# Cross-attention with a mixture of experts: the order of steps around the ends of passes, and work shared with ScalarE

**Profiler page.** How to read it: one execution, slowest core, us unless ns; L and a number is a source line. 1 busy time by engine, 2 the same in 40 slices (tenths; PEclk the granted TensorE clock), 3 DMA queues, 4 the chain that set the end, 5 groups by cost and what they waited for, 6 DMA issues and landing times. The chain is left out here.

```text
span 1324.1 us, 21782 instructions
## 1 busy us (share of the span) xinstructions
PE 1160.5 (88%) x7861; PEld 1016.8 (77%) x7861; DVE 941.8 (71%) x2263; ACT 805.9 (61%) x1392; POOL 348.4 (26%) x319
## 2 busy tenths in 40 slices
PE   2839984898998997997997979799999999999996
PEld 1537763677676775885875867799999999999996
DVE  6765659677686686595694545488888888888883
ACT  3315532554554564453564425399999999999994
POOL 7102132041131221221320202023333333333333
PEclk8859885999998998998998989899999999999998
DMA  5000000110010010010000103578888888888882
GB/s 184 32 17 17 16 33 32 32 64 33 19 47 33 29 37 32 33 33 32 33 17 17 41 1 113 160 228 236 232 219 219 223 234 237 236 226 221 219 223 25
DMA packets 141690, 136.16 MB, mean 103 GB/s; under 512 B 48598, under 2 KB 127584, under 8 KB 141584
## 3 DMA queue, kind: packets, MB, share of 16 engines
q1 hardware_dynamic: 122948, 111.68, 26.7%
q0 software_dynamic: 14304, 18.75, 8.5%
q10 hardware_dynamic: 4332, 4.34, 0.9%
HBM read 109.42 MB, written 25.33 MB: 102 GB/s over the span
## 5 line engine op out<-in xcount | busy, mean ns | idle before, releaser
L1328 DVE TENSOR_TENSOR wlo<-big,whi 128x512 fp32r<-128x512 f32 x312 | 220.1, 717 | 21.5 <-ACT whi L1281 14.3
L569 ACT ACTIVATE shared_hraw<-bank,b1s 128x512 f32<-128x512 f32 x128 | 88.0, 688 | 196.4 <-PE bank L1091 196.2
L1281 ACT CAST whi<-big 128x512 fp32r<-128x512 f32 x312 | 191.1, 615 | 5.4 <-PEq L414 5.1
L1253 PE MATMUL bank<-xhi,whi 128*128 128x256 f32 x624 | 175.7, 282 | 6.7 <-DVE xlo L1342 5.1
L1231 PE MATMUL bank<-whi,hhi 128*128 128x256 f32 x624 | 178.3, 286 | 0.0
L1231 PE MATMUL bank<-whi,hlo 128*128 128x256 f32 x624 | 174.6, 280 | 0.0
L1253 PE MATMUL bank<-xlo,whi 128*128 128x256 f32 x624 | 174.6, 280 | 0.0
L1231 PE MATMUL bank<-wlo,hhi 128*128 128x256 f32 x624 | 174.6, 280 | 0.0
L1253 PE MATMUL bank<-xhi,wlo 128*128 128x256 f32 x624 | 174.6, 280 | 0.0
L1074 PE MATMUL bank<-whs,shared_hhi 128*128 128x256 f32 x512 | 150.0, 293 | 27.4 <-DVE shared_hlo L811 27.4
L811 DVE TENSOR_TENSOR shared_hlo<-shared_hraw,shared_hhi 128x512 fp32r<-128x512 f32 x128 | 89.3, 703 | 117.1 <-ACT shared_hhi L572 115.1
(11 more groups left out here) (274 smaller groups left out, 2691.6 us busy)
## 6 DMA issues: line engine op xcount, KB each, us to landing
big<-in_L_ffn_W_r_dram SPq DMA_DIRECT2D x78, 1024.0 KB, 7.2
qcT<-sorted_tokens SPq DMA_DIRECT2D x39, 260.0 KB, 2.9
xb<-in_x_dram SPq DMA_DIRECT2D x8, 512.0 KB, 4.5
cb<-in_ctx_dram SPq DMA_DIRECT2D x8, 512.0 KB, 3.6
xr<-in_x_dram SPq DMA_DIRECT2D x8, 512.0 KB, 3.6
out_dram<-base ACTq DMA_DIRECT2D x8, 512.0 KB, 2.9
sorted_tokens<-chunk SPq DMA_DIRECT2D x9, 260.0 KB
out_dram<-yt,token POOLq DMA_INDIRECT x78, 4.0
```

Source lines behind the costliest of these rows:

```text
L569: nc.scalar.activation(hraw[:, k % NHB, :], up_bank[k % 2][:, :], ACT.Gelu, bias=b1s[:, k // M, k % M:k % M + 1]).then_inc(gelu_done, 1)
L1253: last = nc.tensor.matmul(ub[:, 0:T], w[i][:, wsl], x_[i][:, k, :], start=k == 0 and t == 0, stop=k == KD - 1 and t == 2)
L1281: nc.scalar.copy(whi[i][:, psl], raw[i][:, psl]).then_inc(t_whi, 1)
L1328: nc.vector.tensor_tensor(wlo[i][:, psl], raw[i][:, psl], whi[i][:, psl].bitcast(fp32), ALU.subtract).then_inc(t_wlo, 1)
```

**Starting point.**

| | before |
|---|---|
| time, median of 3 runs | 1325.37 us |
| time of the profiled execution | 1325.87 us |
| span in its profile | 1324.1 us |
| TensorE busy (PE) | 1160.5 us, 88% |
| its weight loads, which overlap it (PEld) | 1016.8 us, 77% |
| VectorE busy (DVE) | 941.8 us, 71% |
| ScalarE busy (ACT) | 805.9 us, 61% |
| GpSimd busy (POOL) | 348.4 us, 26% |
| mean granted TensorE clock | 0.933 |

**Reference program.**

```python
# per batch; q = layernorm(x), k = v = context
ig = (concat(q, k, v) @ igate_w.T + igate_b).T
fg = (concat(q, k, v) @ fgate_w.T + fgate_b).T
cs = cumsum(log_sigmoid(fg), axis=1)
log_D = where(tril, cs[:, :, None] - cs[:, None, :], -inf) + ig[:, None, :]
D_mat = exp(log_D - max(log_D, axis=-1))
C = (q_h @ k_h.T / sqrt(32)) * D_mat
h = C / (max(abs(C.sum(-1)), exp(-max_log_D)) + eps) @ v_h
x = x + layernorm(h) * ln_scale
# all rows
u = layernorm(x)
shared = sum over 2 experts of gelu(rmsnorm(u) * g_s @ W1_s + b1_s) @ W2_s + b2_s
routed = sum over the 2 best of 8 experts, weighted, of the same with W1_r, W2_r
x = x + u + shared + routed
```

**Patch.** The strings get new orders and new letters. `front` has two more steps: `M` stands between the transposes and the gates, and `c` holds the second half of the split into bf16 parts. `L` does the last unit's second product of the previous batch and `Y` its `finish` (the addition of `base` and the store); both now lie in the next pass, behind `S 0`. The `front` of the second batch (`g`) moves from `FIRST` into `START`, and in `FIRST` the units lie between the other letters. Score block `1` stands ahead of the routing step `A`. ScalarE makes the first rounding (`head16`), the copy into `exp_lhs` and the selected rows of heads 4 to 7; VectorE keeps those of heads 0 to 3. TensorE waits for both before the exponent products. The second context load is issued earlier in the loading engine's order. (Declarations of semaphores and the lines that pass the new functions along are cut.)

```diff
...
@@ -341,16 +342,17 @@
         base_ready = sem("base_ready")
         up_done, gelu_done, hhi_ready, hlo_ready, unit_done, fin_ready = (
             sem(n) for n in ("up_done", "gelu_done", "hhi_ready", "hlo_ready", "unit_done", "fin_ready"))
-        OWN_FRONT, OWN_BACK, OWN_ROUTE = 25, 38, 23
+        OWN_FRONT, OWN_BACK, OWN_ROUTE = 24, 38, 23
+        EH = NH // 2
         U = NS * M
         NW = (J - 1) * (J - 1) * NH
 
 
 
-        START = "f f f w w w f f w w f S w w w 0 w w 0 w w 1 w w 1 w 2 w 2 3 3 T T T V V V W h u X u".split()
-        FIRST = "g g U U g U U g U g U U U g U U S 0 U 0 A 1 U 1 Q F 2 U F 2 B P 3 U 3 D G T E T T R V V V R W X C".split()
-        ORDER = "S 0 H 0 U A 1 U F 1 U Q 2 U F 2 B U P 3 U 3 D U G T E U T U Z T U Z R V U V U V U R U W U X C U".split()
-        ORDER_6 = "S 0 H 0 U A 1 U 1 U Q 2 U 2 B U P 3 U 3 D U T E U T T U V U V V U W U X U U U U".split()
+        START = "f f f f w w w f f w w f f S w w w 0 w w 0 w w 1 w w g 1 w 2 w g 2 3 3 g T T T V V g g V W h g u g u X g".split()
+        FIRST = "S 0 U 0 1 A U 1 F U Q 2 U F 2 B U P 3 U 3 D G M T E U T U T R V U V U V U R U W U X C U c".split()
+        ORDER = "S 0 L H Y 0 U 1 A U 1 F U Q 2 U F 2 B U P 3 U 3 D U G M T E U T U Z T U Z R V U V U V U R U W U X C U c".split()
+        ORDER_6 = "S 0 L H Y 0 U 1 A U 1 U Q 2 U 2 B U P 3 U 3 D U T E U T T U V U V V U W U X U U U U".split()
         assert ORDER.count("U") == U and ORDER_6.count("U") == U and FIRST.count("U") + START.count("u") == U and START.count("w") == PIECES
         att_bank, up_bank, down_bank = psum[0:4], psum[4:6], psum[6:8]
@@ -377,6 +379,10 @@
                         k += 1
                     elif step == "H":
                         parts["hand_over"](b)
+                    elif step == "L":
+                        parts["late"](b - 1)
+                    elif step == "Y":
+                        parts["finish"](b - 1)
                     elif step == "P":
                         parts["base"](b)
                     elif step in "AQBDE" or step == "Z" and b == B - 1:
...
@@ -395,8 +401,8 @@
                         if b + 1 not in backs:
                             backs[b + 1] = parts["back"](b + 1)
                         next(backs[b + 1])
-                if b >= 0:
-                    parts["finish"](b)
+            parts["late"](B - 1)
+            parts["finish"](B - 1)
 
         class Steps:
@@ -434,14 +440,16 @@
                 load(xb, x_v, 1, s_x)
                 sp.wait_ge(s_wls, 1)
                 sp.dma_start(slots_w[PIECES - 1], w_piece(PIECES - 1)).then_inc(s_wlast, 16)
+                sp.wait_ge(state_done, 1)
+                load(cb, c_v, 1, s_c)
                 sp.wait_ge(s_wls, PIECES - 1)
                 load(xr, x_v, 0, s_xr)
                 for b in range(1, B):
                     if b > 1:
                         sp.wait_ge(q_ready, b)
                         load(xb, x_v, b, s_x)
-                    sp.wait_ge(state_done, b)
-                    load(cb, c_v, b, s_c)
+                        sp.wait_ge(state_done, b)
+                        load(cb, c_v, b, s_c)
                     sp.wait_ge(x1_ready, b)
                     load(xr, x_v, b, s_xr)
                 sp.wait_ge(s_zero, 1)
@@ -521,6 +529,7 @@
                         nc.scalar.copy(qcT[:, :, j * P:(j + 1) * P],
                                        att_bank[j][:, :].rearrange("p (k s) -> p k s", s=P)).then_inc(qcT_ready, 1)
                     yield
+                    yield
                     sc.wait_ge(gates_done, b + 1)
                     if b == 0:
                         sc.wait_ge(s_gate, 16 * GATE_LOADS)
@@ -532,8 +541,20 @@
                     own.end()
                     yield
                     yield
+                    sc.wait_ge(rows_ready, b + 1)
+                    nc.scalar.copy(head16, rows[0:KE, :]).then_inc(head_ready, 1)
                     sc.wait_ge(earg_ready, b + 1)
                     nc.scalar.activation(eexp[:, :], earg[:, :], ACT.Exp).then_inc(eexp_ready, 1)
+                    yield
+                    sc.wait_ge(rest_ready, b + 1)
+                    nc.scalar.copy(exp_lhs[FG:KE, :], rest[FG:KE, 1, :])
+                    sc.wait_ge(low_ready, b + 1)
+                    if b == 0:
+                        sc.wait_ge(s_const, 6)
+                    for h in range(EH, NH):
+                        last = nc.scalar.activation(exp_rhs[0:HR, :, h, :], low16[0:HR, :].rearrange("p (j s) -> p j s", s=P),
+                                                    ACT.Copy, scale=negsel[:, h:h + 1])
+                    last.then_inc(exp_act, 1)
                     yield
 
                 def back(b):
...
@@ -710,16 +732,18 @@
 
                     ts(earg[:, 0:NW], earg[:, 0:NW], 0.0, None, ALU.min).then_inc(earg_ready, 1)
 
-                    own.done(nc.vector.tensor_copy(head16, rows[0:KE, :]))
+                    dve.wait_ge(head_ready, b + 1)
                     own.done(stt(rest[:, 0, :], head16, take_one[:, :], rows[0:KE, :], ALU.mult, ALU.add))
                     own.done(nc.vector.tensor_copy(tail16, rest[:, 0, :]))
+                    yield
                     own.done(stt(rest[:, 1, :], tail16, take_two[:, :], rest[:, 0, :], ALU.mult, ALU.add))
-                    nc.vector.tensor_copy(exp_lhs[FG:KE, :], rest[FG:KE, 1, :])
+                    dve.sem_inc(rest_ready, 1)
                     own.done(nc.vector.tensor_copy(low16[0:HR, :], rest[0:HR, 1, :]))
+                    dve.sem_inc(low_ready, 1)
                     low = low16[0:HR, :].rearrange("p (j s) -> p j s", s=P)
                     if b == 0:
                         dve.wait_ge(s_const, 6)
-                    for h in range(NH):
+                    for h in range(EH):
                         last = ts(exp_rhs[0:HR, :, h, :], low, negsel[:, h:h + 1], None, ALU.mult)
                     last.then_inc(lhs_ready, 1)
                     own.end()
...
@@ -956,11 +980,10 @@
 
                     pe.wait_ge(q_ready, b + 1)
                     pe.wait_ge(s_c, 16 * b + 16)
-                    if b > 0:
+                    if b == 1:
+                        pe.wait_ge(hn_ready, J - 1)
+                    if b > 1:
                         pe.wait_ge(hn_ready, J * b)
-                    if b == 1:
-                        pe.wait_ge(logit_read, 1)
-                    if b > 1:
                         pe.wait_ge(gT_ready, b - 1)
                     for j in range(J):
                         for k in range(KD):
@@ -1024,6 +1049,7 @@
                         last.then_inc(score_done, 1)
 
                     pe.wait_ge(lhs_ready, b + 1)
+                    pe.wait_ge(exp_act, b + 1)
                     if b == 0:
                         pe.wait_ge(s_const, 6)
                         scores(0)
@@ -1067,6 +1093,8 @@
                 def second(b, k):
 
                     pe.wait_ge(hlo_ready, U * b + k + 1)
+                    if b > 0 and k == 0:
+                        pe.wait_ge(fin_ready, b)
                     e, m = k // M, k % M
                     wsl = slice(WN + m * D, WN + (m + 1) * D)
                     for j in range(J):
@@ -1094,8 +1122,10 @@
                     if k >= LAG:
                         second(b, k - LAG)
                     if k == U - 1:
-                        for late in range(U - LAG, U):
-                            second(b, late)
+                        second(b, U - 2)
+
+                def late(b):
+                    second(b, U - 1)
 
                 def route(b):
                     yield
...
```

More of the change, by code:

```diff
@@ L329, in xattn_moe_kernel @@
         chain_f, chain_t = sem("chain_f"), sem("chain_t")
+        head_ready, rest_ready, low_ready, exp_act = (sem(n) for n in ("head_ready", "rest_ready", "low_ready", "exp_act"))
         own_act = sem("own_act")
@@ L387, in passes @@
                         parts["idle"]()
-                    elif step in "FGRCfg":
+                    elif step in "FGMRCcfg":
                         f = 0 if step == "f" else 1 if step == "g" else b + 2
@@ L610, in _ @@
                 passes(sc, {"front": front, "back": back, "unit": unit, "hand_over": hand_over, "split": split, "idle": lambda: None,
-                            "base": lambda b: None, "finish": finish, "route": route})
+                            "base": lambda b: None, "finish": finish, "late": lambda b: None, "route": route})
             @block.vector
@@ L946, in _ @@
                 passes(dve, {"front": front, "back": back, "unit": unit, "hand_over": hand_over, "split": split, "idle": lambda: None,
-                             "base": to_add, "finish": finish, "route": route})
+                             "base": to_add, "finish": finish, "late": lambda b: None, "route": route})
             @block.tensor
@@ L1141, in _ @@
                 passes(pe, {"split": lambda n: None, "idle": idle, "front": front, "back": back, "unit": unit, "hand_over": lambda b: None,
```

(2 more changed lines are left out.)

**Estimate beforehand.** TensorE was taken to bound the kernel up to about 850 us whenever it has work; closing its holes (30 + 8 + 15 = 53 us) off 1325 us gave about 1272 us, 8 in 10 between 1252 and 1297 us.

**Outcome.** The kernel now needs 6.4% less time.

The kernel after takes 1241.9 us (median of 4, 1241.27 to 1242.17) against 1325.36 us before: 83.5 us less, a ratio of 0.9364 with a 95% interval of 0.9343 to 0.9386. The forecast was 1272 us with a range of 1252 to 1297 us, so the direction was right and the size was too small.

The account below looks back on a forecast made before the run.

Parts of the forecast that it names:

- the ends of passes: Last unit's low part before the operand chain's second half, last second product later: 6 us back at each of five ends, 30 us.
- the first pass: Units spread between the steps, second batch's front moved into the prologue: 15 us net, after VectorE pays some back.
- the waits inside passes: Waits for the weighted scores, 24.4 us in 13 times; score block 1 ahead of the routing step: perhaps 8 us more.
- the 4.83 us wait: TensorE idle before the last unit's second product, as VectorE made its low part only after the chain of exponent operands.
- one wait of 14.9 us for the normalised rows: First pass: TensorE spent its units early, then stood 14.9 us for VectorE's normalised rows; busy 27.2 of 50 us there.
- The delay of the prologue: VectorE's added front work delays the prologue's chain, paying back some of the first pass's gain, which is 15 us net.
- ScalarE's lateness: At ends of passes, ScalarE's copy and four rows were estimated to end at about the time the state products do.
- The way to a slower kernel that I named: Prologue delay exceeds the first pass's gain, and ScalarE's late rows hold scores at every pass end: 1335 us; slower 0.03.

**Why the prediction was too small.**

**Main cause.** The kernel got 83.5 us faster because the new order closes holes in TensorE's work in the attention stage, and because TensorE's clock then stays up. Of 84.6 us of span, 61.5 us are idle time of TensorE that is gone, and 23.1 us are the same 7861 matmuls running in less time. The granted clock of the stretch up to the third batch's state products rose from 0.79 to 0.86, of the four passes behind it from 0.95 to 0.99, of the rest of the stage from 0.94 to 0.98; the expert stage stayed at 0.98. The order alone, with VectorE doing all of the operand work as before, took 1243.9 us; ScalarE's share alone, in the old order, took 1331.3 us against 1325.8 us. So the work given to ScalarE is not the part that pays.

**Right: where it comes from.** The prediction added up three places: the ends of passes, the first pass and the waits inside passes; it put down no gain for ScalarE's help by itself. Each place was undone alone in the finished kernel (1241.9 us):

| undone | time | loss | forecast gain |
|---|---|---|---|
| ends of passes: low part before the operands' second half, last second product in the next pass | 1280.4 us | 38.5 us | 30 us |
| prologue and first batch: second front moved ahead, units spread | 1274.7 us | 32.8 us | 15 us |
| score block 1 ahead of the first routing step | 1264.3 us | 22.4 us | 8 us |

The losses add up to 93.7 us, more than the whole gain, so they are not independent. Two overlaps are known: with the old ends ScalarE's rows stand ahead of the last gelu, which the kernel before did not have (ScalarE's share alone cost 5.5 us in the old order), and the old first batch has the old place of score block 1 too. Whether each place is also worth more where the others are in place is not shown.

**Wrong: the sum priced a hole by its idle time alone.** This is the step that failed. The forecast's 53 us were all waits of TensorE; measured were 61.5 us of idle time and 23.1 us of busy time, so most of what was missed, 23.1 of 31.6 us, is a term that the sum put at nothing. Behind four of five holes at ends of passes the matmuls ran slower. At one end of a pass before, the 36 matmuls behind the hole of 4.83 us took 7.1 us at a granted clock of 0.56. When that hole and four like it were partly filled with 14 matmuls of no use each, the same 36 took 4.4 us at 1.00, and the kernel ran in 1311.8 us against 1327.3 us for the kernel before on that chip, though TensorE had 70 matmuls more to do. At one of the five ends the matmuls behind the hole (3.32 us there) had not been slow, and nothing was gained there. The prediction counted none of this: the 4.83 us wait was in its sum, the slow matmuls behind it were not. Only the holes at ends of passes were filled in this way; for the other two places the slower matmuls and the lower clock are on record, and that the holes cause them there is argued from this run. In the finished kernel a pass lost 8.4 us (94.8 to 86.4 us in the mean of four): 5.6 us of idle and 2.8 us of busy time.

**Wrong: the first pass was sized by one wait.** I counted its one wait of 14.9 us for the normalised rows, left its other holes out, and kept 15 us for the whole place. That wait is gone, and the like wait in the prologue fell from 16.9 to 12.0 us. Up to the third batch's state products, a stretch that also holds the end of the first pass, the kernel lost 35.9 us: TensorE's idle time there fell from 81.6 to 53.8 us, 27.8 us, and its busy time by 8.2 us. The two stretches, before and after (window, length, busy us and count of PE, PEld, DVE, ACT and POOL, then PE's granted clock, DMA share, GB/s):

```profile
0.00:230.60 230.60, 149.05 (x741) 111.23 (x741) 149.59 (x400) 81.28 (x115) 64.30 (x90) 0.79 0.15 47
```

```profile
0.00:194.66 194.66, 140.88 (x728) 106.78 (x728) 141.36 (x380) 91.47 (x132) 60.92 (x90) 0.86 0.18 56
```

The delay of the prologue was real and small: its first unit's matmul came at 93.99 us in place of 91.99 us. Before, the last 83.5 us of that stretch ran at a granted clock of 0.80; after, the last 82.7 us ran at 0.98.

**Wrong: one wait inside the passes was sized as a wait alone.** Putting the routing step back ahead of score block 1 made TensorE wait 2.90 us in place of 0.67 us, and the 16 matmuls behind it took 3.62 us in place of 2.03 us, at a granted clock of 0.60 over the 4.3 us from there. In the whole kernel it cost 22.4 us, where I had put 8 us: the seven waits came to 17.5 us in place of 5.9, and TensorE's busy time grew by 10.0 us. The loss was uneven: of four full passes two were longer by 5.9 and 4.9 us, one by 1.1 us and one not at all.

**Nearly right, and of little weight: ScalarE's lateness.** I estimated that ScalarE's rows would end at about the time the state products do. They end a little later (1.2 us at the first end): TensorE waits 11.9 us at six ends for them. With VectorE writing all eight rows in the new order, it waits 7.7 us at six ends for the operand, and the kernel takes 1243.9 us. The way to a slower kernel that I named, these rows and the delayed prologue together, did not come about.

The Trainium skill ("TensorE: Matmul & The Clock Gate", "HAM oscillation — how this bites in real kernels") says of a kernel that waits for DMA between blocks that these gaps send TensorE's clock down again and that the next block then starts slow. The run with the filled hole agrees: 0.56 behind the whole hole, 1.00 where useless matmuls filled it but for 1.79 us. At the old ends of passes the load of gelu's table, 1.28 us, starts only behind ScalarE's rows and so lies ahead of the last low part; in the kernel before it ended while VectorE's chain still ran. The Trainium skill ("ScalarE: Activation LUTs", "What ACT_TABLE_LOAD costs") gives about 1283 ns for such a load, and the trace agrees.

**What to carry to other kernels.**

When TensorE bounds a stage, price a hole by its idle time and by the matmuls behind it, which may run slower: compare the same group of instructions behind a hole and elsewhere, or put useless matmuls into the hole, which here made the kernel 15.4 us faster. Before moving work to a less busy engine, look at what stands behind it in that engine's own order: ScalarE's four rows stood ahead of the gelu that fed the very low part that TensorE waited for, and a new place for a few steps in the order gave what moving the work did not (1243.9 us against 1331.3 us).

**What the runs showed of the hardware that was not expected.**

The clock can also be low where TensorE has just been busy. In the kernel after, these stretches follow each other (window, length, busy us and count of PE, PEld, DVE, ACT and POOL, then PE's granted clock, DMA share, GB/s):

```profile
180.00:184.00 4.00, 4.00 (x32) 3.74 (x30) 3.86 (x5) 2.38 (x4) 0.00 (x0) 1.00 0.00 0
184.00:187.00 3.00, 3.00 (x23) 2.67 (x23) 2.73 (x11) 1.90 (x2) 0.00 (x0) 0.96 0.00 0
187.00:190.00 3.00, 3.00 (x14) 2.81 (x13) 1.65 (x4) 2.61 (x4) 2.28 (x4) 0.50 0.00 0
```

The granted clock was 0.50, the lower of its two levels (1.2 GHz of 2.4), from 187 to 190 us, with TensorE busy through these 10 us; its last idle time lay before 180 us (4.57 us busy of 175 to 180, 3.11 us of 170 to 175). The kernel before shows the like ahead of its hole of 3.32 us: a granted clock of 0.70 from 312 to 317 us, with TensorE busy through the 12 us before, and 1.00 behind the hole. No run here shows why the clock fell there.

One selected row of 24 x 512 bf16 took ScalarE 0.64 us (2.56 over 4) and VectorE 0.27 to 0.35 us (2.18 and 2.81 over 8). The half that moved to ScalarE thus takes as long there as the whole did on VectorE.
